# Three of four early x loads are each held back until one column slice of the projection weights has landed

## The chip, the cores and the metric

The kernel runs on all 8 NeuronCores of one Trainium2 chip, as one launch. Each core works on its own 2 of the 16 sequences and never talks to another. The metric is the time in microseconds of the slowest core. Three runs of the kernel before took 1078.58, 1078.72 and 1091.18 us; the median is 1078.72 us.

## The reference

x has the shape (16, 2048, 1024) in float32. What is computed for each sequence:

```
x = x + layernorm( attention( layernorm(x) ) )
x = x + layernorm( complex_linear( layernorm(x) ) )

attention: q = x @ Wq + bq (16 heads of 64), k, v = x @ Wk + bk, x @ Wv + bv (4 heads of 64)
           rotary on q and k; scores = q k^T / 8; causal mask; softmax; times v; @ Wo + bo
complex_linear: [xr Wr^T - xi Wi^T + br, xr Wi^T + xi Wr^T + bi],
           Wr and Wi (512 x 512) each unfolded from two small tensor-train factors
```

## The kernel before, in words

A core has 32 tiles of 128 tokens (16 for each of its two sequences), numbered g = 0 to 31. Each tile passes through the same steps: statistics of the first layer norm (`st1`, VectorE, L714 to L719), its scale and shift (`rs1`, GpSimd, L928 to L934), the normalized bf16 tile (`xb`, GpSimd, L940), eight transposes (`xt`, TensorE, L552) and their copy out of PSUM (`xtc`, VectorE, L724), the projection to q, k, v in three column slices of 512 (`qkv` g, nb with nb = 0 to 2, TensorE, one bias matmul L565 and eight L568 each), the rotary products (`rot`, VectorE, L741 and L743, and `rotp`, GpSimd, L959), transposes of q (`qt`, TensorE, L602) and k (`kt`), scores, exponentials on ScalarE, attention times v, the output projection with `wo`, and the complex linear layer with `wffn`.

Nothing here is ordered by a scheduler at run time. `plan()` (L62) simulates the engines once when the program is built and fixes one list of steps for each engine, which that engine then follows in order, waiting on semaphores. The planner is told fixed arrival times: slice nb of the projection weights at 18 + 8 nb us (L241) and x tile g at 19 + 3 g us, tile 0 at 5 us (L243). The beginnings of the lists that it gives are:

- TensorE: xt 0, qkv 0,0 (9 matmuls), qkv 0,1 (4), xt 1, qkv 0,1 (5), xt 2, qt 0, qkv 0,2 (9), qkv 1,0, ...
- VectorE: st1 0, (unfolding of the linear layer's weights), xtc 0, rot 0,0, st1 1, st1 2, xtc 1, st1 3, rot 0,1, st1 4, qtc 0, xtc 2, rot 0,2, ...
- GpSimd: rs1 0, xb 0, rotp 0,0, rs1 1, xb 1, rs1 2, xb 2, rs1 3, rotp 0,1, rs1 4, xb 3, xb 4, rotp 0,2, ...
- SyncE (all x loads and y stores): load 5, load 6, store 0, load 7, ...

Ahead of these lists each engine that issues DMAs sends the first loads. SyncE's queue (q1 in the profile, `hardware_dynamic`) carries x tile 0, the small factors, the cosine and sine tables, an identity, and then x tiles 1 to 4, all without a wait (L1032 to L1039). GpSimd's queue (q0, `software_dynamic`) carries an identity, a factor, the qkv bias, and then the projection weights, which are cast from float32 to bf16 on the way: for each column slice nb two DMAs of 4 blocks of rows (L906). Both add 16 to the semaphore `s_wq[nb]`, so 32 means that the slice is in. Behind these GpSimd's queue carries the other biases and `wo` (L914 to L919), after which GpSimd clears the key buffer in two memsets (L921, L922).

The x tiles are held in five buffers (`X_BUFS` = 5). Tile g + 5 is loaded when `x1` of tile g, the first residual sum on VectorE (L830), has read its buffer.

Of the kernel before, what the change touches and what calls it, by code (L numbers as in the profile page):

```python
# [376 lines left out]
def build_nc():  # L377
# [18 lines left out]
    with contextlib.ExitStack() as st:  # L396
# [76 lines left out]
        def sem(name):  # L473
            return st.enter_context(nc.semaphore(name))
# [4 lines left out]
        s_wq = [sem(f"wqkv_in{k}") for k in range(3)]  # L479
# [550 lines left out]
        @block.sync  # L1030
        def _(s):
            s.dma_start(out=xf[0][:], in_=x_d[0, 0:128, :]).then_inc(s_xf[0], 16)  # L1032
            s.dma_start(out=g2f[:], in_=g2_d).then_inc(s_g2, 16)
            s.dma_start(out=dlt[:], in_=dlt_d).then_inc(s_g2, 16)
            s.dma_start(out=cost[:], in_=cos_d).then_inc(s_tab, 16)
            s.dma_start(out=sint[:], in_=sin_d).then_inc(s_tab, 16)
            s.dma_start(out=eyef[:], in_=eye_d).then_inc(s_eye, 16)
            for g in range(1, X_BUFS):
                s.dma_start(out=xf[g][:], in_=x_d[0, g * 128:(g + 1) * 128, :]).then_inc(s_xf[g], 16)  # L1039
            for what, g in order["SP"]:  # L1040
                sq, i = divmod(g, NT)
                if what == "load":
                    s.wait_ge(v_x1, 2 * (g - X_BUFS + 1))
                    s.dma_start(out=xf[g % X_BUFS][:], in_=x_d[sq, i * 128:(i + 1) * 128, :]).then_inc(s_xf[g % X_BUFS], 16)
                else:
                    s.wait_ge(g_y, g + 1)
                    s.dma_start(out=y_d[sq, i * 128:(i + 1) * 128, :], in_=x1f[g % X1_BUFS][:]).then_inc(s_y[g % X1_BUFS], 16)
            for k in range(X1_BUFS):
                s.wait_ge(s_y[k], 16 * len(range(k, NTILES, X1_BUFS)))
# [56 lines left out]
```

## Time and profile before

| what | value |
|---|---|
| median of three runs | 1078.72 us |
| the profiled execution, its own time | 1078.85 us |
| its span on the slowest core (core 4) | 1077.3 us |
| span of the other cores | 1071.9 to 1076.0 us |
| TensorE busy | 939.0 us, 87% |
| VectorE, ScalarE, GpSimd busy | 56%, 60%, 47% |
| DMA share in slices of 1/40 of the span, from the first | 9, 9, 0, 1, 1, 1, 1, 1 ... |

The table is read from the page of the profiled execution. "Busy" is time in which the engine executed an instruction. The last line gives, in tenths, how busy the 16 DMA engines were on average in each slice of 27 us: they are full in the first two slices, and nearly idle in all later ones. All times below count from the start of the span of core 4.

### The profile page before, as it was taken

Reading aid. Unit: us, or ns where it says so; the run is one execution under the profiler, and the core shown is the slowest. Engines: PE = TensorE matmul, PEld = TensorE weight load, DVE = VectorE, ACT = ScalarE, POOL = GpSimd, SP = SyncE. Lnnn points to the kernel's source line nnn. Section 1 sums busy time; section 2 is a strip of 40 time slices with the busy share of each in tenths; the row PEclk is TensorE's granted clock in tenths of the full one; section 3 lists DMA queues with packets and bytes.
Section 4 is the critical chain, followed back from the end, with each engine's and each line's share of the span. In section 5 each row is a group of like instructions: output and inputs, shape, how many; then the busy total and the mean of one; then the engine's idle time right before and its main releaser. Section 6 shows DMA issues by size and latency. Waiting matters only on the chain.

```text
span 1077.3 us, 28010 instructions; the slowest of 8 cores (1071.9 to 1077.3 us)
## 1 busy us (share of the span) xinstructions
PE 939.0 (87%) x8613; PEld 498.8 (46%) x8768; DVE 599.3 (56%) x1327; ACT 648.5 (60%) x713; POOL 506.0 (47%) x883
## 2 busy tenths in 40 slices
PE   1699988999898999899999889888999999998873
PEld 1245444445454455455555444544445555554441
DVE  4479765655556445445569776556545554444322
ACT  1044345666566877787842335755768687788860
POOL 8557554553454334344348665455435443433212
PEclk9999989999999999999999999999999999999987
DMA  9901111110011001101101111111100110000000
GB/s 194 153 9 41 60 41 41 41 40 21 21 41 40 21 22 40 41 2 40 42 24 56 41 41 40 41 40 40 41 21 21 41 40 21 15 9 22 21 21 19
DMA packets 14731, 42.22 MB, mean 39 GB/s; under 512 B 1472, under 2 KB 4704, under 8 KB 14592
## 3 DMA queue, kind: packets, MB, share of 16 engines
q1 hardware_dynamic: 9744, 34.22, 8.8%
q0 software_dynamic: 4848, 6.21, 4.1%
q8 instruction: 80, 1.31, 0.5%
q14 instruction: 59, 0.48, 0.1%
HBM read 29.85 MB, written 16.78 MB: 43 GB/s over the span
## 4 chain that ended last, share of the span: by engine, by line
PE 63%; DVE 12%; issue 10%; ACT 5%; POOL 5%; DMA 2%; DVEq 1%; POOLq 0%; ACTq 0%
PE s_ps L657 15%; PE dn_ps L568 10%; PE dn_ps L675 9%; PE dn_ps L636 9%; PE dn_ps L593 9%; ACT e_s L896 5%; DMA wqkv_s<-wqkv 2%; PE dn_ps L621 1%; PE dn_ps L565 1%; DVE st L838 1%; DVE x1f L830 1%; PE dn_ps L633 1%; DVE x1f L772 1%; PE dn_ps L590 1%; DVE st L818 1%
## 5 line engine op out<-in xcount | busy, mean ns | idle before, releaser
L896 ACT ACTIVATE e_s<-s_ps,cbias 128x1024 bf16<-128x1024 f32 (+1 forms) x576 | 593.9, 1063 | 309.1 <-PE s_ps L657 287.8
L657 PE MATMUL s_ps<-qt_s,kt_s 128*128 128x512 bf16 x1004 | 306.5, 381 | 24.3 <-ACT e_s L896 18.5
L675 PEld LDWEIGHTS dn_ps<-v_s,e_s 128*128 128x128 bf16 x4220 | 175.8, 98 | 146.2 <-issue 99.8
L675 PE MATMUL dn_ps<-v_s,e_s 128*128 128x65 bf16 x4220 | 201.6, 194 | 29.8 <-ACT e_s L896 16.5
L568 PE MATMUL dn_ps<-wqkv_s,xt_s 128*128 128x512 bf16 x684 | 200.1, 391 | 13.7 <-DMA wqkv_s<-wqkv 11.7
L966 POOL TENSOR_SCALAR_AFFINE_SELECT e_s<-e_s 128x512 bf16<-128x512 bf16 x128 | 81.8, 640 | 159.2 <-ACT e_s L896 158.8
L636 PE MATMUL dn_ps<-wo_s,ctxt 128*128 128x512 bf16 x487 | 138.7, 384 | 2.4 <-DVE ctxt L807 1.5
L593 PE MATMUL dn_ps<-wffn_s,x1t 128*128 128x512 bf16 x467 | 140.0, 387 | 0.6
L959 POOL TENSOR_TENSOR rot<-pa,pb 128x256 bf16<-128x256 f32 (+1 forms) x96 | 70.2, 731 | 128.0 <-DVE pb L743 124.7
L657 PEld LDWEIGHTS s_ps<-qt_s,kt_s 128*128 128x128 bf16 x1088 | 82.2, 97 | 85.6 <-issue 58.0
L818 DVE BATCH_NORM_STATS2 st<-dn_ps 128x6 f32<-128x512 f32 x63 | 43.9, 696 | 121.7 <-PE dn_ps L636 121.3
L568 PEld LDWEIGHTS dn_ps<-wqkv_s,xt_s 128*128 128x128 bf16 x704 | 67.5, 100 | 67.0 <-issue 8.6
L880 ACT ACTIVATE sqs<-rot 128x1024 bf16<-128x1024 bf16 x32 | 33.7, 1053 | 70.1 <-POOL rot L959 70.0
L636 PEld LDWEIGHTS dn_ps<-wo_s,ctxt 128*128 128x128 bf16 x504 | 48.7, 98 | 52.7 <-issue 3.2
L741 DVE TENSOR_TENSOR pa<-dn_ps,cos_s 128x512 f32<-128x512 f32 (+1 forms) x88 | 52.4, 595 | 36.2 <-PE dn_ps L568 36.1
L959 POOL TENSOR_TENSOR rot<-pb,pa 128x256 bf16<-128x256 f32 (+1 forms) x96 | 70.1, 730 | 0.0
L593 PEld LDWEIGHTS dn_ps<-wffn_s,x1t 128*128 128x128 bf16 x480 | 46.4, 99 | 49.4 <-issue 4.1
L756 DVE BATCH_NORM_STATS2 st<-dn_ps 128x6 f32<-128x512 f32 x60 | 41.4, 690 | 40.5 <-PE dn_ps L593 40.1
L855 DVE TENSOR_TENSOR ctxs<-dn_ps,recipd 128x256 bf16<-128x256 f32 x118 | 50.1, 424 | 21.4 <-DVE recipd L851 20.8
L851 DVE RECIPROCAL recipd<-dn_ps 128x4 f32<-128x4 f32 x118 | 21.0, 178 | 73.1 <-PE dn_ps L675 72.4
L830 DVE SCALAR_TENSOR_TENSOR x1f<-dn_ps,rs,xf 128x512 f32<-128x512 f32 x63 | 44.3, 744 | 16.3 <-POOL rs L1006 16.3
L743 DVE TENSOR_TENSOR pb<-dn_ps,sin_s 128x512 f32<-128x512 f32 (+1 forms) x88 | 52.1, 592 | 0.0
(126 smaller groups left out, 1010.1 us busy)
## 6 DMA issues: line engine op xcount, KB each, us to landing
xf<-x SPq DMA_DIRECT2D x32, 512.0 KB, 3.5
y<-x1f SPq DMA_DIRECT2D x32, 512.0 KB, 2.6
wqkv_s<-wqkv POOLq DMA_DIRECT2D x6, 512.0 KB, 26.2
wo_s<-wo POOLq DMA_DIRECT2D x2, 1024.0 KB, 38.1
bqkvb<-bqkv POOLq DMA_DIRECT2D x1, 384.0 KB, 10.2
cos_s<-costab SPq DMA_DIRECT2D x1, 256.0 KB, 6.9
sin_s<-sintab SPq DMA_DIRECT2D x1, 256.0 KB, 11.6
bob<-bo POOLq DMA_DIRECT2D x1, 256.0 KB, 28.6
```

The lines of the kernel that those rows point to most:

```text
L568: mm = t.matmul(o, xt[g % 2][:, c * 128:(c + 1) * 128], wqkv[:, c * 1536 + nb * 512:c * 1536 + (nb + 1) * 512], start=False, stop=(c == 7))
L593: mm = t.matmul(o, x1t[g % 2][:, c * 128:(c + 1) * 128], wffn[:, c * 1024 + nb * 512:c * 1024 + (nb + 1) * 512], start=False, stop=(c == 7))
L636: mm = t.matmul(o, ctxt[g % 2][:, c * 128:(c + 1) * 128], wo[:, c * 1024 + nb * 512:c * 1024 + (nb + 1) * 512], start=False, stop=(c == 7))
L657: mm = t.matmul(ps[:, o + 512 * n:o + 512 * n + 512], ktv[:, j, kv_slot(g, blk)], qt[g % QT_BUFS][:, 4 * H * 128:(4 * H + 4) * 128], start ...
L675: mm = t.matmul(ps[:, o + h * 65:o + (h + 1) * 65], esb[:, es + (4 * n + h) * 128:es + (4 * n + h + 1) * 128], vsb[:, at:at + 65], start=( ...
L741: v.tensor_tensor(out=bass.AP(pa[q % 3], 0, [[512, 128], [64, w], [2, 32], [1, 2]]), in0=src, in1=bass.AP(cost, i * 32, [[512, 128], [0, w ...
L743: v.tensor_tensor(out=bass.AP(pb[q % 3], 0, [[512, 128], [64, w], [2, 32], [1, 2]]), in0=src, in1=bass.AP(sint, i * 32, [[512, 128], [0, w ...
L818: v.bn_stats(out=st2[:, 6 * nb:6 * nb + 6], in_=f32_of(("wo", g, nb))).then_inc(v_st2, 1)
L830: v.scalar_tensor_tensor(out=x1f[g % X1_BUFS][:, cs], in0=f32_of(("wo", g, nb)), scalar=rs2[g % 2][:, 0:1], in1=xf[g % X_BUFS][:, cs], op0 ...
L896: a.activation(out=esb[:, es:es + w], in_=ps[:, o:o + w], func=AF.Exp, scale=0.125, bias=cbias[g % 2][:, 0:1]).then_inc(a_e, 1)
L959: op = p.tensor_tensor(out=out, in0=in0, in1=in1, op=ALU.subtract)
L966: p.affine_select(out=esb[:, es:es + 512], in_=esb[:, es:es + 512], pattern=[[0, 4], [1, 128]], compare_op=ALU.is_ge, fill=zero, base=0, c ...
```

## The change

Before x tile 1 is issued, SyncE waits until both halves of column slice 0 of the projection weights have landed; before tile 2 it waits for slice 1, and before tile 3 for slice 2. Tile 4 has no wait of its own, but stands behind tile 3 in SyncE's program. The planner and all of its lists stay as they are.

```diff
@@ -1036,6 +1036,8 @@
             s.dma_start(out=sint[:], in_=sin_d).then_inc(s_tab, 16)
             s.dma_start(out=eyef[:], in_=eye_d).then_inc(s_eye, 16)
             for g in range(1, X_BUFS):
+                if g < 4:
+                    s.wait_ge(s_wq[g - 1], 16 * 2)
                 s.dma_start(out=xf[g][:], in_=x_d[0, g * 128:(g + 1) * 128, :]).then_inc(s_xf[g], 16)
             for what, g in order["SP"]:
                 sq, i = divmod(g, NT)
```

## Rows read from the trace of the kernel before

**Rows 1.** The page: the span, and the busy time of each engine.

```profile
span 1077.3 us, 28010 instructions; the slowest of 8 cores (1071.9 to 1077.3 us)
PE 939.0 (87%) x8613; PEld 498.8 (46%) x8768; DVE 599.3 (56%) x1327; ACT 648.5 (60%) x713; POOL 506.0 (47%) x883
```

**Rows 2.** The chain of waits, first 70 us: start us, us, what, count.

```profile
4.19 23.02 DMA wqkv_s<-wqkv
...
27.71 3.63 PE dn_ps L568 x8
...
44.96 1.01 PE dn_ps L602 x8
```

**Rows 3.** GpSimd's issues of weights in time order: start us, us, engine, line, what.

```profile
4.19 0.78 POOL L906 DMA_DIRECT2D wqkv_s<-wqkv  x1
5.66 0.79 POOL L906 DMA_DIRECT2D wqkv_s<-wqkv  x1
7.12 0.81 POOL L906 DMA_DIRECT2D wqkv_s<-wqkv  x1
```

**Rows 4.** The DMA view at those three issues; last column: us from issue to landing.

```profile
wqkv_s<-wqkv POOLq DMA_DIRECT2D x1, 512.0 KB, 23.0
wqkv_s<-wqkv POOLq DMA_DIRECT2D x1, 512.0 KB, 27.6
wqkv_s<-wqkv POOLq DMA_DIRECT2D x1, 512.0 KB, 32.8
```

**Rows 5.** SyncE's issue of x tile 4, and in the DMA view its landing.

```profile
7.14 0.70 SPq L1039 DMA_DIRECT2D xf<-x  x1
xf<-x SPq DMA_DIRECT2D x1, 512.0 KB, 18.8
```

**Rows 6.** Queues, 12 to 24 us: packets, MB, share of 16 engines' time.

```profile
q0 software_dynamic: 894, 0.89, 53.1%
q1 hardware_dynamic: 643, 2.04, 52.4%
```

**Rows 7.** The same view, 24 to 36 us.

```profile
q0 software_dynamic: 1970, 1.96, 118.1%
```

**Rows 8.** The same view, 42 to 54 us.

```profile
q0 software_dynamic: 971, 1.93, 106.8%
```

**Rows 9.** Flights in the DMA view: all x tiles (median), and the cosine table.

```profile
xf<-x SPq DMA_DIRECT2D x32, 512.0 KB, 3.5
cos_s<-costab SPq DMA_DIRECT2D x1, 256.0 KB, 6.9
```

**Rows 10.** VectorE in time order, 31 to 44 us: in brackets the idle time before.

```profile
31.51 0.69 DVE L741 TENSOR_TENSOR pa<-dn_ps,cos_s 128x512 f32<-128x512 f32 x1 [14.20 <-PE dn_ps L568]
...
34.41 0.69 DVE L714 BATCH_NORM_STATS2 st<-xf 128x6 f32<-128x512 f32 x1
...
35.86 0.21 DVE L719 BATCH_NORM_AGGREGATE mv<-st 128x2 f32<-128x12 f32 x1 [0.17 <-DVE st L715]
38.70 0.69 DVE L724 COPY xt_s<-dn_ps 128x1024 bf16<-128x1024 bf16 x1 [2.63 <-PE dn_ps L552]
39.31 0.68 DVE L714 BATCH_NORM_STATS2 st<-xf 128x6 f32<-128x512 f32 x1
...
41.18 0.21 DVE L719 BATCH_NORM_AGGREGATE mv<-st 128x2 f32<-128x12 f32 x1 [0.60 <-DVE st L715]
41.30 0.66 DVE L741 TENSOR_TENSOR pa<-dn_ps,cos_s 128x512 f32<-128x512 f32 x1
...
42.48 0.68 DVE L714 BATCH_NORM_STATS2 st<-xf 128x6 f32<-128x512 f32 x1
```

**Rows 11.** GpSimd's second memset in time order.

```profile
21.27 4.36 POOL L922 MEMSET kt_s<- 64x5120 bf16 x1
```

**Rows 12.** The DMA view: flight of the second half of `wo`.

```profile
wo_s<-wo POOLq DMA_DIRECT2D x1, 1024.0 KB, 41.1
```

**Rows 13.** TensorE in time order: its first use of the output projection's bias.

```profile
72.14 0.38 PE L633 MATMUL dn_ps<-bob,r 128*128 128x512 bf16 x1 [0.27 <-issue]
```

## The prediction

> **What bounds the kernel now.** I read the page first. TensorE is busy 939.0 of a span of 1077.3 us [rows 1], so over the whole span it is the bound, and no other engine comes near it. The change touches only DMAs of the first microseconds, so the second view is the chain of waits over the first 70 us. There the end is set by something else: from 4.19 us the chain runs for 23.02 us along a DMA of the projection weights; TensorE gets its first projection matmul at 27.71 us; then the chain goes through VectorE and GpSimd to the transposes of q at 44.96 us [rows 2]. From there TensorE is nearly always busy. As every engine follows a fixed list, and nothing later depends on the clock on the wall, whatever moves the transposes of q (qt 0) by t moves the end by about t. All of the change is decided by what happens to this one instruction.
>
> The DMA view and the time order give the landings. The second halves of the weight slices 0, 1 and 2 were issued at 4.19, 5.66 and 7.12 us [rows 3] and took 23.0, 27.6 and 32.8 us [rows 4]: they landed at 27.2, 33.3 and 39.9 us. The last of the x tiles, tile 4, issued at 7.14 us, landed 18.8 us later, at 25.9 us [rows 5]. So before the change all x tiles are in long before anybody reads the later ones, and they fly ahead of slice 0.
>
> **The change part by part.** Three waits are added on SyncE. They cost SyncE nothing, since its next command, load 5, waits for the first residual sum of tile 0, which comes after more than 70 us. What is queued behind each wait is an x tile: tile 4 behind tile 3. Nothing of GpSimd's queue moves.
>
> *Term 1, the weights come earlier.* From 12 to 24 us both queues work: SyncE's moves 2.04 MB and the weights' 0.89 MB [rows 6]. From 24 to 36 us the weights are nearly alone and their queue moves 1.96 MB, which is 0.163 MB/us [rows 7]. So 2.04 MB of x displace 1.96 - 0.89 = 1.07 MB of weights, 0.52 MB each. A tile is 0.524 MB and displaces 0.275 MB, or 1.7 us. Slice 0 loses four tiles that now fly ahead of it: 27.2 - 6.8 = 20.4 us. Slice 1 has tile 1 ahead of it, so three are gone: 33.3 - 5.1 = 28.2 us. Slice 2 has tiles 1 and 2 ahead: 39.9 - 3.4 = 36.5 us. The bounds for slice 2: no gain at all gives 39.9 us; if a byte of x displaced a whole byte of weights, a tile were worth 3.2 us and slice 2 landed at 33.5 us. I take 36.5 us, since it comes from the two windows directly.
>
> *Term 2, an x tile's flight when issued late.* With idle engines x tiles take 3.5 us (median of all 32), and the cosine table, issued while other transfers were on the way, 6.9 us [rows 9]. Those are the bounds: 3.5 and 6.9 us. Between them: a tile has 128 packets, 8 for each of 16 engines. A packet of SyncE's queue took 52.4% of 192 us over 643, 0.156 us; one of the weights' queue 0.114 us in the same window [rows 6], and one of `wo`, which follows the weights, 106.8% of 192 us over 971, 0.211 us [rows 8]. If the queues take turns, 8 packets of x need 8 x (0.156 + 0.211) = 2.9 us beside `wo` and 2.2 us beside the weights. The part of a flight that isn't packets is 3.5 - 8 x 0.156 = 2.3 us. So I take 5.2 us for tile 3 and 4.5 us for tiles 1 and 2.
> The Trainium skill (DMA: Bandwidth & Descriptors, Anatomy of one DMA) gives a fixed part of about 2.0 us and 436 GB/s for a DMA issued by GpSimd, with no other traffic in the formula; an estimate by that page is 3.2 us for a tile, and the sum at the end would come to +0.2 us instead of +2.3. Against its use here speaks the row of the cosine table, 6.9 us for half a tile.
>
> *Tile 1.* Slice 0 at 20.4, 0.1 for the wait, 4.5 of flight: 25.0 us. The projection qkv 0,0 waited for slice 0 from before, so it starts 6.8 us earlier, at 20.9, and rot 0,0 at 31.51 - 6.8 = 24.7 us [rows 10]; it takes 1.2 us, so VectorE wants tile 1 at 25.9. It is there. GpSimd is free from 25.6 us, when its second memset ends [rows 11]. So far the head runs 6.8 us ahead, and tile 1 costs nothing: its cover is rot 0,0, with 0.9 us to spare.
>
> *Tile 2.* 28.2 + 0.1 + 4.5 = 32.8 us. The statistics of tile 2 would have been wanted at 34.41 - 6.8 = 27.6 us [rows 10], and start at 32.8. Of the 6.8 us, 1.6 are left. xt 1 and the rest of qkv 0,1 are done by then; xtc 1, behind these statistics on VectorE, ends at 32.8 + 1.7 + 0.7 = 35.2 us.
>
> *Tile 3.* 36.5 + 0.1 + 5.2 = 41.8 us. VectorE wants it at 35.2 us and before the change started its statistics (st1 3) at 39.31 us [rows 10]. They now start at 41.8, 2.5 us later than before. Behind st1 3 on VectorE stands rot 0,1, which feeds rotp 0,1 and so qt 0; GpSimd too has rs1 3 ahead of rotp 0,1. Nothing covers this wait: TensorE has qt 0 and qkv 0,2 next in its list and can't take other work. One small gain: from the start of st1 3 to the end of its aggregate it took 2.1 us, the same steps for tile 2 1.7 us [rows 10], with GpSimd at work on xb in between; GpSimd is now idle there, so I take off 0.2 us. Net +2.3 us at rot 0,1, hence at qt 0.
>
> *Tile 4.* Issued right behind tile 3, in the same queue: one more tile's packets, 2.9 us, so 44.7 us. It is wanted at 42.48 + 2.3 = 44.8 us. It just costs nothing. If it comes late, copy qtc 0 waits behind it on VectorE; that starts at 48 us, so it has 2 us more.
>
> The later transfers: total bytes are the same and the DMA engines are full in both cases, so `wo` lands when it did. Its last half took 41.1 us [rows 12] and was issued before the memset at 21.27 us [rows 11], so it was in by 62.4 us, and the output projection starts at 72.14 us [rows 13]. The clock of TensorE: it starts a dense stretch at qt 0 in both cases and idles before it in both; I cost that at nothing, with 1 us either way in the range.
>
> **Sum.** +2.3 us on the profiled execution's own 1078.85 us (span 1077.3): 1081.15, which I round to 1081.1. That execution lies 0.1 us from the median of the runs, 1078.72, so no correction is due.
>
> **Rivals.**
>
> *B, the weights are faster, and the gain wins.* If slice 2 lands early enough that tile 3 is in before 39.3 us, the kernel gets faster. That needs slice 2 at 34.0 us with my flight, or a flight of 2.7 us with my slice 2. With the low bounds of both terms tile 3 lands at 33.5 + 0.1 + 3.5 = 37.1 us, and st1 3 starts 2.2 us early: 1076.5 us. The most that can be had is given by tile 2: st1 3 at 35.2 instead of 39.31, so -4.1 us, 1074.7 us. For it: weights alone fill all engines, 118% [rows 7], and a stream without a second queue might run still better. Against: the three waits make x fly beside weights again, in turn.
>
> *C, x tiles fly slower, and the weights gain little.* The other side: slice 2 at 38.5 to 39.9 us, tile 3 with the cosine table's 6.9 us. Then it lands at 45.5 to 46.9 us and st1 3 starts 6.2 to 7.6 us late: 1085 to 1086.4 us. It decides from the point at which tile 3 lands after 44 us. For it: the DMA engines are oversubscribed all the time, and one slow engine of 16 holds a landing back. Against: x had more than half of the traffic from 12 to 24 us [rows 6], so it isn't starved.
>
> *D, nothing changes,* since tile 3 lands within half a microsecond of its old use, or the waits are met when they are reached. The second can't be: slice 0 lands after 20 us and SyncE reaches the wait at 3.8 us.
>
> **How the numbers follow.** Forecast (tile 3 late by 0.5 to 5 us): 0.53. B: 0.23, of it a third for gains above 2 us. C: 0.17. D: 0.07. The predicted time is the forecast's, 1081.1 us. The range 1075.5 to 1086 us takes in the bounds of both terms and most of B and C. 2% is 21.6 us, about what a measurement of this kernel can tell from no change. The most that can be won is 4.1 us and the worst bound is 7.6 us; to be slower by 2%, tile 3 would have to land after 61 us, when even `wo` is in. So within 2% 0.97, faster 0.01, slower 0.02, for what no row shows.
>
> **What will show it.** First projection matmul near 20.9 us instead of 27.71: term 1 right. SyncE's issues of tiles 1, 2 and 3 near 20.5, 28.3 and 36.6 us. VectorE idle before st1 3 on "DMA xf<-x" for about 6 us, and st1 3 at 41.8 us. qt 0 near 47.3 us. If qt 0 comes before 44.96 us, B holds, and tile 3's landing says which term was off. If qt 0 moves but the end doesn't, the claim that the head carries over one to one is wrong.

## The result

The change makes the kernel slower by about 8 us: 1086.67 us (median of 20 runs, 1085.75 to 1136.91) against 1078.62 us (median of 20 runs of the kernel before). The ratio of this to before is 1.0069, 95% interval 1.0054 to 1.0084. In some runs the cores of one die show a lower granted clock than the others and take longer; the ratios and intervals leave out those that lie over 1.5% above the fastest, and the medians include them, save for the kernel f1b, of whose six runs only the other three are used. The prediction was 1081.1 us, with a range of 1075.5 to 1086 us. The sign was right and the size too small: 2.3 us of loss were forecast, and the time lies just outside the range.

The page of the changed kernel, slowest core (core 6), its own time 1087.36 us. In the first two slices of 27 us TensorE is busy 3 and 2 tenths, against 1 and 6 before; from there on the rows look alike.

```profile
span 1085.7 us, 28013 instructions; the slowest of 8 cores (1082.1 to 1085.7 us)
PE 938.1 (86%) x8613; PEld 498.9 (46%) x8768; DVE 599.2 (55%) x1327; ACT 648.9 (60%) x713; POOL 507.2 (47%) x883
```

TensorE does the same 938 us of work (939.0 before, [rows 1]) in a span that is 8.4 us longer: nothing was added but waiting. The chain of waits of the head says which (start us, us, what):

```profile
7.11 31.09 DMA wqkv_s<-wqkv
38.26 8.34 DMA xf<-x
46.76 0.69 DVE st L714
...
50.60 1.60 POOL rot L959 x2
52.20 0.24 issue
52.44 1.01 PE dn_ps L602 x8
```

Before, this chain went from slice 0 of the weights through projection, rotation and tile 1 to the transposes of q at 44.96 us [rows 2]. Now it is slice 2 of the weights, at once followed by the flight of x tile 3, 8.34 us, then the statistics of that tile. The transposes of q start at 52.44 us, 7.5 us later. VectorE in time order shows the same from the side of the reader (idle time before in brackets):

```profile
24.16 0.69 DVE L741 TENSOR_TENSOR pa<-dn_ps,cos_s 128x512 f32<-128x512 f32 x1 [7.20 <-PE dn_ps L568]
...
27.75 0.69 DVE L714 BATCH_NORM_STATS2 st<-xf 128x6 f32<-128x512 f32 x1 [2.31 <-DMA xf<-x]
...
38.87 0.69 DVE L714 BATCH_NORM_STATS2 st<-xf 128x6 f32<-128x512 f32 x1 [9.51 <-DMA xf<-x]
...
46.76 0.69 DVE L714 BATCH_NORM_STATS2 st<-xf 128x6 f32<-128x512 f32 x1 [5.65 <-DMA xf<-x]
```

The first rotation starts at 24.16 us, 7.4 us earlier than on core 4 before [rows 10]: the weights did come early. Then each of tiles 1, 2 and 3 makes VectorE wait, 2.31, 9.51 and 5.65 us. The statistics of tile 3, at 39.31 us before [rows 10], start at 46.76.

The DMA view at the six issues of the weights, in order, gives the flights; the issues start at 3.41, 4.17, 4.91, 5.64, 6.38 and 7.11 us:

```profile
wqkv_s<-wqkv POOLq DMA_DIRECT2D x1, 512.0 KB, 13.0
wqkv_s<-wqkv POOLq DMA_DIRECT2D x1, 512.0 KB, 15.8
wqkv_s<-wqkv POOLq DMA_DIRECT2D x1, 512.0 KB, 17.9
wqkv_s<-wqkv POOLq DMA_DIRECT2D x1, 512.0 KB, 22.0
wqkv_s<-wqkv POOLq DMA_DIRECT2D x1, 512.0 KB, 24.8
wqkv_s<-wqkv POOLq DMA_DIRECT2D x1, 512.0 KB, 31.1
```

So the slices were complete at 20.0, 27.6 and 38.2 us (forecast: 20.4, 28.2, 36.5; before: 27.2, 33.3, 39.9 by [rows 3, 4]). Core 6 is the latest of the eight for slice 2: the mean over the cores is 20.4, 28.0 and 36.9 us, against 26.1, 32.6 and 39.7 before. The x tiles 1, 2 and 3, issued at 20.03, 27.68 and 38.26 us, and tile 4 right behind, took:

```profile
xf<-x SPq DMA_DIRECT2D x1, 512.0 KB, 7.6
xf<-x SPq DMA_DIRECT2D x1, 512.0 KB, 11.0
xf<-x SPq DMA_DIRECT2D x1, 512.0 KB, 8.3
xf<-x SPq DMA_DIRECT2D x1, 512.0 KB, 11.4
```

The forecast had 4.5 us for tiles 1 and 2 and 5.2 us for tile 3. The mean over the eight cores is 7.9, 10.2 and 9.0 us for tiles 1, 2 and 3. Where the time of tile 3 goes is seen in the queues. From 38.3 to 41.4 us, the first 3 us after its issue, the view has one queue only, the one of GpSimd (packets, MB, share of 16 engines' time), and from 41 to 46 us both:

```profile
q0 software_dynamic: 246, 0.50, 102.9%
...
q0 software_dynamic: 281, 0.56, 71.4%
q1 hardware_dynamic: 165, 0.62, 35.7%
```

Not one packet of x moved for 3 us, and the view from 41.4 to 41.8 us has none either, so the lag is some 3.5 us. Then 165 packets of x moved in the 4.2 us from 41.8 to 46, so that the 128 of one tile need about 3.3 us, where the forecast had 2.9. So the flight of 8.3 us is a lag of some 3.5 us, 3.3 us of packets, and 1.5 us of rest.

### The profile page after: what moved, and what is told of

The parts are those of the page before. It is cut to its first block, busy times and chain, and to the rows that moved or that the text cites. A ratio compares the mean times of both kernels' runs of the same rounds, so it can differ in the third digit from the quotient of the medians.

```text
span 1085.7 us, 28013 instructions; the slowest of 8 cores (1082.1 to 1085.7 us)
## 1 busy us (share of the span) xinstructions
PE 938.1 (86%) x8613; PEld 498.9 (46%) x8768; DVE 599.2 (55%) x1327; ACT 648.9 (60%) x713; POOL 507.2 (47%) x883
## 4 chain that ended last, share of the span: by engine, by line
PE 64%; DVE 11%; issue 9%; POOL 5%; ACT 5%; DMA 4%; DVEq 1%; POOLq 0%; ACTq 0%; SPq 0%
PE s_ps L657 16%; PE dn_ps L568 10%; PE dn_ps L675 10%; PE dn_ps L636 9%; PE dn_ps L593 9%; ACT e_s L896 5%; DMA wqkv_s<-wqkv 3%; PE dn_ps L621 1%; PE dn_ps L565 1%; PE dn_ps L633 1%; DMA xf<-x 1%; DVE x1f L830 1%; DVE x1f L772 1%; DVE st L818 1%; PE dn_ps L590 1%
## 5 line engine op out<-in xcount | busy, mean ns | idle before, releaser
L741 DVE TENSOR_TENSOR pa<-dn_ps,cos_s 128x512 f32<-128x512 f32 (+1 forms) x88 | 52.4, 596 | 29.7 <-PE dn_ps L568 29.6
L756 DVE BATCH_NORM_STATS2 st<-dn_ps 128x6 f32<-128x512 f32 x60 | 41.4, 691 | 40.5 <-PE dn_ps L593 40.0
L830 DVE SCALAR_TENSOR_TENSOR x1f<-dn_ps,rs,xf 128x512 f32<-128x512 f32 x63 | 44.3, 744 | 16.4 <-POOL rs L1006 16.4
```

What stands on the lines that cost most here:

```text
L741: v.tensor_tensor(out=bass.AP(pa[q % 3], 0, [[512, 128], [64, w], [2, 32], [1, 2]]), in0=src, in1=bass.AP(cost, i * 32, [[512, 128], [0, w ...
L830: v.scalar_tensor_tensor(out=x1f[g % X1_BUFS][:, cs], in0=f32_of(("wo", g, nb)), scalar=rs2[g % 2][:, 0:1], in1=xf[g % X_BUFS][:, cs], op0 ...
```

## The experiments

The kernels below carry short names in brackets (e1 to e6, f1b, f2b). The three theories are these. **A**: what the end follows is the landing of tile 3; it comes late since it is issued late, into DMA engines that are full of GpSimd's backlog, where a tile sent to an otherwise silent queue needs 8 us or more; tiles that follow in a train don't pay the lag again. **B**: every wait costs its own share, some 2.5 us. **C**: the loss is TensorE's, which starts its projection early, then idles and works at the low clock level. C had something for it: the record of the granted clock has 0.50 (the 1.2 GHz level) from 30 to 52 us in the changed kernel, and 1.00 from 38 to 50 us before. But behind the transposes of q, where TensorE takes up its work, the first seven projection matmuls take the same 3.19 us in both kernels (before, then changed):

```profile
46.20 3.19 PE L568 MATMUL dn_ps<-wqkv_s,xt_s 128*128 128x512 bf16 x7
...
53.67 3.19 PE L568 MATMUL dn_ps<-wqkv_s,xt_s 128*128 128x512 bf16 x7
```

The bias matmul and the eight matmuls behind them take 2.0 us before (from 49.61 to 51.64) and 2.3 us now (from 57.09 to 59.42). So the slow stretch behind these transposes is at most some 0.3 us longer than before, whatever the record of the clock says.

### Only tile 1 waits (e1_first_wait)

```diff
-                if g < 4:
+                if g < 2:
                     s.wait_ge(s_wq[g - 1], 16 * 2)
```

> Only tile 1 waits (for slice 0); tiles 2, 3 and 4 follow it at once. Theory A (the loss of the change is tile 3 alone, issued late into a queue full of weights): slice 0 lands near 20 us, tile 1 near 28 us, tiles 2 to 4 by 33 us, slices 1 and 2 as before at 33 and 40 us. Statistics of tile 3 start near 37 us, the transposes of q (qt 0) near 42.5 us instead of 44.96, and the time is 1076 us: faster than before by 2 to 3 us. Theory B (any x tile issued late costs its share, each wait about 2.5 us of the 8): 1081 us. Theory C (the loss is TensorE's idle time at the low clock level after the early start of the projection, not a tile): the first projection starts early here too, so a loss of some us stays, 1080 us or more.

Measured: 1074.83 us (8 runs) against 1078.09 us; ratio 0.9971, interval 0.9960 to 0.9981. This is faster than the kernel before, and 1.2 us better than the 1076 us of A. VectorE in time order, slowest core (core 2):

```profile
28.93 0.69 DVE L714 BATCH_NORM_STATS2 st<-xf 128x6 f32<-128x512 f32 x1 [2.84 <-DMA xf<-x]
30.99 0.69 DVE L714 BATCH_NORM_STATS2 st<-xf 128x6 f32<-128x512 f32 x1 [0.46 <-DMA xf<-x]
...
35.40 0.69 DVE L714 BATCH_NORM_STATS2 st<-xf 128x6 f32<-128x512 f32 x1
```

Tile 1, issued at 20.57 us, flew 8.2 us and still kept VectorE waiting 2.84 us, but the three behind it, issued at 20.95, 21.48 and 21.96 us, landed at 30.9, 33.1 and 35.2 us, about 2 us apart, and tile 3 wasn't waited for: its statistics start at 35.40 us, 3.9 us earlier than before (3.5 us in the mean over the cores). B and C both said 1080 us or more; the projection starts early here too, and nothing is lost by it. The earlier slice 0, the gain that the change was seen to hold, can be had without the loss.

### Only tile 3 waits (e3_third_only)

```diff
-                if g < 4:
+                if g == 3:
                     s.wait_ge(s_wq[g - 1], 16 * 2)
```

> Only tile 3 waits (for slice 2), tile 4 stands behind it; tiles 1 and 2 are sent at once as before. Theory A: slice 2 lands near 37 to 38 us as in the changed kernel, tile 3 about 8 us later, near 46 us, and the time is that of the changed kernel, 1085.5 to 1087 us. Theory B (each wait costs its share): about 1081 us. Theory C (idle time and clock after an early first projection): slice 0 lands near 24 us instead of 20, less idle time, so about 1083 us.

Measured: 1086.38 us (4 runs), ratio 1.0073, interval 1.0057 to 1.0090: all of the loss of the change, with one of its three waits. Slice 2 was in at 36.4 us, tile 3, issued at 36.53 us, flew 9.6 us, and VectorE waited for it:

```profile
46.27 0.69 DVE L714 BATCH_NORM_STATS2 st<-xf 128x6 f32<-128x512 f32 x1 [11.25 <-DMA xf<-x]
```

### Two waits (e2_two_waits)

```diff
-                if g < 4:
+                if g < 3:
                     s.wait_ge(s_wq[g - 1], 16 * 2)
```

> Tile 1 waits for slice 0, tile 2 for slice 1; tiles 3 and 4 follow tile 2 at once. Theory A (what counts is when tile 3 lands, and the lag before a late tile is paid once for a train of tiles, not once for each): tiles 2, 3 and 4 are issued near 28 us, tile 2 lands near 37 us, tile 3 about 2.5 us behind it near 39.5 us, qt 0 near 45.3 us, time 1079 us, about that of the kernel before. Theory B (every tile issued late has its own 8 us): tile 3 near 45 us, 1084 us or more.

Measured: 1081.72 us (5 runs), ratio 1.0037, interval 1.0024 to 1.0051: 3.4 us slower than before, 2.7 us more than A had said, and less than B. Tiles 2, 3 and 4, issued at 27.94, 28.32 and 28.93 us, flew 11.0, 13.4 and 15.8 us: landings at 38.9, 41.7 and 44.7 us. The distance of 2.8 us is as A has it, but the first flight is 11 us, as that of tile 2 in the changed kernel was. I had again taken too little for it (9 us). The tile flies while the broadcast of a bias and the first rows of `wo` come up in GpSimd's queue; what that costs it is shown by the next kernel.

### The backlog taken away from tile 3 (e4_wo_late)

In the changed kernel, GpSimd issues the two later biases and `wo` after xb of tile 2 instead of near 14 us, so that its queue is empty when tile 3 is sent.

```diff
-                if n_ev == 2:
+                if n_ev == 7:
                     p.dma_start(out=bob[:], ...
                     ...
                     p.dma_start(out=bffnb[:], ...
+                if n_ev == 2:
                     p.wait_ge(g_xb, 1)
```

> The changed kernel, with the two biases and wo issued by GpSimd only after xb of tile 2 (near 40 us) instead of at 14 us, so that GpSimd's DMA queue is empty when tile 3 is issued. Theory A (a late tile flies long because GpSimd's queue holds a backlog that all 16 engines work off first and beside it): slice 2 near 37 us, tile 3 lands 3.5 to 4.5 us after its issue instead of 8.3 us, near 41 us, qt 0 near 47 us, time 1081 us. Rival A2 (the long flight has another cause, such as SyncE's queue starting slowly after a pause, or the memory's load by eight cores at once): flight of tile 3 stays above 7 us, time 1085 us or more. The output projection starts near 75 us, wo lands near 57 us, so wo's delay should cost nothing by either.

Measured: 1081.33 us (7 runs), ratio 1.0053, interval 1.0012 to 1.0094; six runs lie between 1080.8 and 1081.8 us, and one of 1096.32 us widens the interval. The flights of tile 3 and, issued 0.4 us behind it, tile 4, and the queues from 35.9 to 37 and from 36 to 41 us (GpSimd's has no packet in either):

```profile
xf<-x SPq DMA_DIRECT2D x1, 512.0 KB, 4.4
...
xf<-x SPq DMA_DIRECT2D x1, 512.0 KB, 5.9
...
q1 hardware_dynamic: 8, 0.03, 11.9%
...
q1 hardware_dynamic: 261, 0.98, 73.4%
```

4.4 us instead of 8.3 (4.2 instead of 9.0 in the mean over the cores): the lag is gone together with the backlog. That rules out a queue of SyncE that starts slowly after a pause. It doesn't rule out the other half of A2, memory that answers late under load, since without the backlog the memory has less to do as well. Slice 2 also landed earlier, at 35.8 us here against 38.2 on core 6 of the changed kernel; but that core was a late one, and in the mean the gain is 1.0 us (35.8 against 36.9). So of the 5.8 us by which tile 3 lands earlier in the mean (40.1 against 45.9), 1.0 is slice 2 and 4.7 is the flight. The kernel wins 8.0 - 3.2 = 4.8 us on the changed one; 0.5 us is given back, as GpSimd spends 2.7 us on the issues ahead of the rotation (next run).

The same trace says where the long flight of tile 2 comes from. Issued at 27.97 us, while slice 2 was on its way but nothing was queued behind it, tile 2 took

```profile
xf<-x SPq DMA_DIRECT2D x1, 512.0 KB, 7.6
```

against 11.0 us in the changed kernel; the means over the cores are 7.8 and 10.2 us. So it pays the same 8 us as tile 1, and the other 2 to 3 us belong to the biases and `wo`.

Tile 1 is of use here too: it flew 7.8 us in this kernel, where 2 MB of weights were still queued behind, and 7.6 us in the changed one, where `wo` and the biases came on top. So the lag doesn't grow with all that is queued; it is there when there is a backlog and not when there is none.

### The control: the kernel before with the later issue (e5_before_wo_late)

> The kernel before with the same later issue of the biases and wo: the control for e4. Before the change the weights' slices 1 and 2 and x tiles were in time, so by every theory the time stays at 1078.6 us within 1.5 us; if the weights land earlier without wo beside them, slice 0 lands before 27.2 us and the time falls by as much, at most 2 us.

Measured: 1080.04 us (10 runs), ratio 1.0032, interval 1.0002 to 1.0062 (one run of 1095.39 us widens it), slower by 1.9 us, a little more than the 1.5 us allowed. The weights gained little, as the mean over the cores has slice 0 in at 26.0 us against 26.1 and slice 2 at 38.9 against 39.7, and GpSimd's 2.7 us for four issues now stand between xb 2 and the rotation that qt 0 waits for (rotp 0,1): from the start of rot 0,1 on VectorE to the transposes of q it takes 5.1 us (40.07 to 45.18 us), against 3.7 us before (41.30 to 44.96 us, [rows 2, 10]). Where a DMA is issued on GpSimd costs time there, whatever the queue does.

### The tiles from ScalarE's queue (e6_act_queue)

The waits and issues of tiles 1 to 4 are moved unchanged from SyncE to the head of ScalarE's list (shown against the kernel before).

```diff
+            for g in range(1, X_BUFS):
+                if g < 4:
+                    a.wait_ge(s_wq[g - 1], 16 * 2)
+                a.dma_start(out=xf[g][:], in_=x_d[0, g * 128:(g + 1) * 128, :]).then_inc(s_xf[g], 16)
             for ev in order["ACT"]:
                 ...
-            for g in range(1, X_BUFS):
-                s.dma_start(out=xf[g][:], in_=x_d[0, g * 128:(g + 1) * 128, :]).then_inc(s_xf[g], 16)
             for what, g in order["SP"]:
```

> The changed kernel with its three waits and the issues of x tiles 1 to 4 moved from SyncE's DMA queue to ScalarE's, which carries nothing else. Theory A (the lag before the first packet, 3.5 us for tile 3, is the weights' queue in the 16 DMA engines): tile 3 flies 8 to 9 us from this queue too, and the time is that of the changed kernel, 1086 to 1087 us. Rival A3 (it belongs to SyncE's queue, which had been silent for 15 us or more): a flight near 5 us and 1083 us.

Measured: 1086.19 us (4 runs), ratio 1.0077, interval 1.0061 to 1.0093: as the changed kernel. Tiles 1, 2 and 3, issued at 20.38, 27.87 and 36.61 us, flew:

```profile
xf<-x ACTq DMA_DIRECT2D x1, 512.0 KB, 8.1
xf<-x ACTq DMA_DIRECT2D x1, 512.0 KB, 10.8
...
xf<-x ACTq DMA_DIRECT2D x1, 512.0 KB, 9.3
```

The lag doesn't belong to SyncE's queue. With e4 this puts it where the queues meet: in the DMA engines or in the memory behind them.

### Earlier triggers (f1b_half_triggers, f2b_first_half)

Each slice's first half gets its own semaphore, `s_wh`, and TensorE waits for both (these lines are left out below). In the first kernel tiles 1 and 2 are sent when half of slice 0 is in, tiles 3 and 4 when half of slice 1 is; in the second all four at the first of these points.

```diff
-                if g < 4:
-                    s.wait_ge(s_wq[g - 1], 16 * 2)
+                if g in (1, 3):                      # f2b: if g == 1
+                    s.wait_ge(s_wh[g // 2], 16)      # f2b: s_wh[0]
```

> Earlier triggers: tiles 1 and 2 are sent when the first half of slice 0 is in (near 16.5 us), tiles 3 and 4 when the first half of slice 1 is in. Theory A (an x tile needs 8 us from issue under the backlog, then 2.5 us for the next one): slice 0 near 20.5 us, tile 1 near 24.5 us, tile 2 near 27 us, tile 3 issued near 23.5 us and in by 32 us, slice 1 near 30 us, qt 0 near 39 us, time 1072.5 us, 6 us faster than before. Theory B (each late tile costs its share): no better than the kernel in which tile 1 alone waits, 1075 us or more.

> All four tiles are sent when the first half of slice 0 is in (near 16.5 us). Theory A: slice 0 near 20.5 us, tiles 1 to 4 land from 24.5 to 32 us, all before VectorE wants them, but the four fly ahead of slice 1, which lands near 32 us; qt 0 near 41 us, time 1074.5 us, between the kernel with half triggers for two groups and the one in which only tile 1 waits, or equal to the latter.

Measured for f1b: 1073.53, 1074.03 and 1074.87 us, ratio 0.9965, interval 0.9949 to 0.9981: faster than before by about 4 us, where 6 were expected, and not to be told from e1. On core 6 of its profile tile 3, issued at 26.3 us and not near 23.5 as expected, is still the one that VectorE waits for, until 34.39 us (in e1 it was in at 33.1); slice 1 landed at 29.6 us. Measured for f2b: 1076.62 us (11 runs), ratio 0.9988, interval 0.9976 to 0.9999, faster by 1.3 us only. The order of the two was as expected, but f2b is worse than e1, against the expectation: with the four tiles sent from 16.4 us on, slice 1 landed at 32.3 us instead of 30.3 us in e1, and TensorE waited for it:

```profile
32.42 0.58 PE L567 MATMUL dn_ps<-bqkvb,r 128*128 128x512 bf16 x1 [8.98 <-DMA wqkv_s<-wqkv]
```

### From the head to the end

The start of the transposes of q, and the span, each a mean over the eight cores of the profiled execution:

| kernel | transposes of q, us | span, us |
|---|---|---|
| before | 43.7 | 1074.8 |
| changed | 51.7 (+8.0) | 1083.5 (+8.6) |
| tile 1 waits | 40.2 (-3.5) | 1072.6 (-2.3) |
| tiles 1, 2 wait | 46.9 (+3.2) | 1077.7 (+2.9) |
| tile 3 waits | 51.2 (+7.5) | 1083.0 (+8.2) |
| changed, `wo` late | 46.6 (+2.9) | 1077.9 (+3.0) |
| before, `wo` late | 45.1 (+1.3) | 1076.4 (+1.5) |
| changed, ScalarE's queue | 51.4 (+7.7) | 1082.1 (+7.3) |

A line through the 64 pairs of single cores has a slope of 0.96. In the mean, what the head loses the end loses; of the one gain, a part is lost on the way.

## Why the prediction was wrong

**Term 1, the weights come earlier: right.** On core 6, 20.0 and 27.6 us stand against the forecast's 20.4 and 28.2, and slice 2 landed at 38.2, not 36.5. But that core was late: the means over the cores, 20.4, 28.0 and 36.9 us, are within 0.4 us of all three forecasts. The gains are a little smaller than forecast (5.8, 4.6 and 2.9 us in the mean, against 6.8, 5.1 and 3.4), in part since core 4, from which the rows came, was a late one before. With `wo` late slice 2 is in at 35.8 us in the mean, so the transfers queued behind it, which hadn't been counted, delay it by 1 us.

**Term 2, the flight of a late tile: this step failed.** 7.6, 11.0 and 8.3 us stand against 4.5, 4.5 and 5.2 us. The part that consists of packets was worked out well enough (2.9 us, measured 3.3 for tile 3); what was wrong was "the part of a flight that isn't packets is 3.5 - 8 x 0.156 = 2.3 us": it was 5.0 us. That part was taken from tiles that flew through idle engines, and held to be the same under load. With a backlog in GpSimd's queue no packet of x moves for the first 3 us and more. The upper bound was too low as well: 6.9 us from the cosine table [rows 9], which was issued at 2.4 us, a microsecond before the first of the weights. For tile 3 the two terms together are 1.7 + 3.1 = 4.8 us on core 6, and the forecast of 41.8 us became 46.6; in the mean over the cores they are 0.4 + 3.8 us, so that nearly all of the miss is the flight.

**The estimate that was set aside.** The estimate of 3.2 us by the Trainium skill (DMA: Bandwidth & Descriptors, Anatomy of one DMA) was set aside for a longer flight, and the measured ones are longer still under load; with an empty GpSimd queue, 4.4 us, it is nearer. (With 3.2 in place of 5.2 us the sum comes to +0.3 us, not the +0.2 that is written.) The same page of the Trainium skill (Queues, rings and completion order) says that an engine takes the queues in turn, packet by packet. The trace agrees once both have packets under way: from 25 to 26 us of the changed kernel it shows

```profile
q1 hardware_dynamic: 55, 0.23, 60.9%
q0 software_dynamic: 57, 0.06, 47.3%
```

but a turn is had only after the lag.

**Tile 1 costs nothing: wrong, though it did not decide.** VectorE waited 2.31 us for it. **Tile 2:** forecast at 32.8, it was read at 38.87 us. This alone would have eaten the gain: the statistics of tile 3 could have started at 41.1 us at the earliest, 1.8 us later than before. Tile 3 was later still. Tile 2 too flew behind the lag, and 2 to 3 us longer for the biases and `wo` (e4). **Tile 3** is the one that bounds, as forecast; alone it makes all of the loss (e3). **The aggregate's 0.2 us** was no gain: from the start of the statistics to the end of the aggregate it still took 2.1 us (46.76 to 48.87). **Tile 4 costs nothing:** right, no wait before its statistics on this core, though only because tile 3 was late too: it landed at 50.0 us, not 44.7. **The head carries over one to one:** right in the mean (8.0 and 8.6 us), not on each core: on core 4, the slowest before, the transposes of q start 7.0 us later and the span is 6.6 us longer, on core 6, the slowest now, 8.5 and 11.3 us. The maximum over the cores moved by 8.4 us.

Rival C had the direction, "x tiles fly slower", and 1085 to 1086.4 us, just short of the 1086.67 measured; it got 0.17. It came close by two errors that cancel in part: it had the weights gain little, where they gained about as forecast, and it took 6.9 us for the flight, where tile 3 needed 8.3, and 9.0 in the mean. Against it stood that x had more than half of the traffic from 12 to 24 us [rows 6], but those tiles had been issued together with the weights, not behind them. The range left C's last 0.4 us out.

What stays open: why the lag is 3.5 us. The runs show that it needs a backlog in another queue (e4), that it isn't tied to the queue that waits (e6), that a train pays it once (e1, e2), and that it isn't longer with more queued behind (tile 1 in e4 and in the changed kernel). How much the engines have taken on ahead, or whether it is the memory that answers late under load, no run here separates. Nor do they say how the biases and `wo` lengthen the flight of tile 2.

## What to carry to other kernels

Holding back a transfer that isn't urgent does give its bandwidth to the one that is, but the transfer itself then starts behind a backlog: price its flight from a transfer that was issued into full queues, not from one through idle engines, and count back from the moment when its reader wants it. Hold back the whole train at one early point, rather than each piece at its own: here one wait ahead of four tiles won 3 us (1.3 us at a point 4 us earlier still), and three waits lost 8. When a wait is keyed to a landing, look at what else is queued behind that landing, since it keeps the engines full for the piece that you release.

## What the runs showed that was not expected

- A tile of 512 KB issued from an otherwise silent queue needs 3.5 us in steady state [rows 9], 4.4 us with a second tile behind it (e4), and 7.6 to 11.0 us beside a full second queue; in the changed kernel the first packet of tile 3 comes some 3.5 us after its issue.
- When what was queued behind slice 2 in the same queue was issued later, slice 2 landed 1.0 us earlier and tile 2, in the other queue, flew 2.4 us less (means over the cores, e4 against the changed kernel).
- Four DMA issues on GpSimd take 2.7 us of that engine, and cost the kernel before 1.9 us when they stood in the wrong place (e5).
